# A graph network kernel: dense blocks from unit 2 on, and a twelfth pass

## Chip, cores and metric

The kernel runs on one core of one Trainium2 chip. The metric is the device time of one execution in microseconds; shown is the median of the runs. One further execution is recorded by the hardware profiler, and all rows below are from it.

## The reference

12,500 nodes with 16 features and 412,500 edges (200,000 drawn pairs in both directions and one loop per node), sorted by destination. Two layers, each on a layer-normalised, rectified copy of x and added to x:

```python
h = relu(layernorm(x))
h = relu(h @ pre_w1 + pre_b1) @ pre_w2 + pre_b2          # 16 -> 256 -> 256
msg = relu(h[src] @ conv_w + conv_b)                     # 256 per edge
agg = segment_sum(msg, dst)                              # 256 per node
out = relu(concat([h, agg]) @ post_w1 + post_b1) @ post_w2 + post_b2
x = x + tanh(out)
h = relu(layernorm(x))
x = x + segment_sum(h[dst][dst], src)                    # second layer, 16 per node
```

## The kernel before, in words

**Tiling.** Edges stand in 403 supertiles of 1024 edges (8 tiles of 128), nodes in 98 blocks of 128 and 25 units of 4 blocks (512 nodes). Sixteen supertiles go with each unit, with 3 left over at the end. Messages depend on the source node alone, so the prelude computes them once per node and stores them in `msg_table` in HBM, a row of 768 bfloat16 values (three parts whose sum is the float32 message).

**Per supertile, gathered (sparse).** GpSimd issues 8 indirect DMAs (line 880), each of which gathers 128 message rows of 1536 bytes into one of three slots (two in `gat_f`, one split over `hT` and `x_sb`). TensorE sums them by destination within a window of 64 nodes with one-hot matrices (line 1828, 24 matmuls), ScalarE copies the sums, TensorE turns them (line 1840), VectorE adds them to the frame of the unit in `agg` (line 1457). A gather of supertile o waits until the sums of o - 3 are done.

**Per supertile, always.** VectorE builds one-hots (lines 1443 and 1445), TensorE multiplies them into counts for the second layer (line 1852), ScalarE copies them, SP stores them. A unit has 16 such tasks.

**Dense blocks.** From unit `DENSE_FROM` = 3 on, the first 4 of a unit's 16 supertiles aren't gathered. A block is the 4096 edges of those four; their destinations span less than 136 nodes (`SLOTS`). For each node of it VectorE builds one-hots of its edges' sources (`build_windows`, lines 1473 and 1475; 34 groups for a pair of blocks), TensorE multiplies them into a dense count matrix (line 1863), ScalarE keeps it (line 994, `keep_windows`). A *pass* then multiplies the whole message table (98 blocks, loaded by SP in 28 sub-passes of 3 or 4) with the count matrices of two blocks: `multiply_sub` (line 1878, 588 matmuls of 272 columns), after ScalarE's `stage_sub` (line 1004). `add_block` (line 1500) adds the result to `agg`.

**Order of the work.** No planner: each engine has its own written-out sequence (`unit_between` on VectorE, ScalarE and TensorE, `store_unit` on SP, `gather` on GpSimd), tied by semaphores. Before, pass v (v = 0 to 10) runs in units 2v + 1 and 2v + 2, 28 of their 32 tasks, and makes the blocks of units 2v + 3 and 2v + 4, that is of the pair behind. While it runs, the windows of pass v + 1 are built, but not in the last pass (`more=False`, units 21 and 22). Units 23 and 24 have no pass. Units 5 to 20 are a hardware loop, the others are written out. In each unit w from 3 on the second layer has a round for unit w - 3; the network of a unit (`up_from_agg`, `down_of`) runs in the two units behind it, and VectorE clears its frame in task 1 of unit w + 2 (line 1489). A last part handles the three spare supertiles, unit 24 and the tail of the second layer.

**Prelude.** SP loads the weights in a queue of DMAs, among them one that lists the first destination of each dense tile (line 599, 704 words of 4 bytes; SP waits for it at line 616 and loads it at lines 619 and 623). VectorE finds which edges belong to each slot: 12 sets of 128 windows (`WIN_SETS` = passes + 1), each instruction 12 * 128 elements wide (lines 1341 to 1413), with GpSimd fetching the sets by indirect DMA (lines 843 and 851) from a list that SP packs and stores (lines 655 and 658) and copies seven times with a shift (line 665). Between these stand VectorE's parts of the message computation (lines 1236 and 1242). VectorE then checks its conditions, sets a flag, and copies the first indices (line 1431), which the first gather waits for. If a condition on the edges fails, the flag sends all engines down a general path, tile by tile.

Of the kernel before, what the change touches and what calls it, by code (L numbers as in the profile page):

```python
# [7 lines left out]
P = 128  # L8
# [8 lines left out]
TILES = 8  # L17
# [22 lines left out]
DENSE_FROM = 3  # L40
DENSE = 4
SPARSE = 16 - DENSE
DENSE_PAIRS = (UNITS - DENSE_FROM) // 2
# [11 lines left out]
LIST_ROWS = DENSE_BLOCKS * PACKED // P  # L55
# [14 lines left out]
def gnn_kernel(nc, x, src, dst, dst_flat, pre_w1, pre_b1, pre_w2, pre_b2, conv_w, conv_b,  # L70
# [8 lines left out]
    with ctx:  # L79
# [11 lines left out]
        packed_list = nc.dram_tensor("packed_list", [SHIFTS * DENSE_BLOCKS * PACKED], i32).ap()  # L91
# [115 lines left out]
        def span(first, *shape):  # L207
# [27 lines left out]
        looked = near_words[:, 384:384 + WIN_SETS * P].bitcast(i32).rearrange("p (g n) -> p g n", g=WIN_SETS)  # L235
        firsts_f = near_words[:, 1920:1920 + WIN_SETS * DENSE * TILES].rearrange("p (g n) -> p g n", g=WIN_SETS)
        firsts_c = near_words[:, 2304:2304 + WIN_SETS * DENSE * TILES].rearrange("p (g n) -> p g n", g=WIN_SETS)
        cols = [near_words[:, 2700 + i:2701 + i] for i in range(8)]
        sets = [near_words[:, 2720 + i * WIN_SETS:2720 + (i + 1) * WIN_SETS] for i in range(8)]
        looked_c = acc[:, :, :].rearrange("p b f -> p (b f)")[:, 0:WIN_SETS * P].rearrange("p (g n) -> p g n", g=WIN_SETS)  # L240
        packed = unit_zq[:, :, :].rearrange("p a b -> p (a b)")[:, 256:256 + DENSE_BLOCKS * DENSE * TILES].bitcast(i32)\
            .rearrange("p (b n) -> p b n", b=DENSE_BLOCKS)
        packed_pad = unit_zq[0:DENSE_BLOCKS, 1, 448:448 + 64].bitcast(i32)
        rel, inside, high = (span(6448 + i * 1536, WIN_SETS, P) for i in range(3))
        key_rows, lo_rows = (span(12000 + i * 1536, WIN_SETS, P) for i in range(2))
# [340 lines left out]
        def _(sp):  # L586
# [5 lines left out]
            def load_square(tile, dram, loaded):  # L592
# [23 lines left out]
            sp.wait_ge(firsts_listed, 16)  # L616
# [36 lines left out]
            lists = packed_list[0:DENSE_BLOCKS * PACKED].rearrange("(b e) -> b e", e=PACKED)  # L653
# [9 lines left out]
            for s in range(1, SHIFTS):  # L663
                first = s * LIST_ROWS * P
                sp.dma_start(packed_list[first:first + (LIST_ROWS - 1) * P].rearrange("(p n) -> p n", n=5 * P),
                             packed_list[s * SHIFT:s * SHIFT + (LIST_ROWS - 1) * P].rearrange("(p n) -> p n", n=5 * P))                  .then_inc(shifted, 16)
# [62 lines left out]
            with sp.If(flag_of(sp, 0) < 1):  # L729
# [15 lines left out]
                store_unit(UNITS - 2)  # L745
                store_unit(UNITS - 1)
# [70 lines left out]
        def _(pool):  # L817
# [66 lines left out]
            with pool.If(flag_of(pool, 0) < 1):  # L884
                for o in range(first_gather(5)):
                    gather(o, o % (2 * SLOT))
                with pool.Fori(5, UNITS) as w:
                    for place in range(SPARSE):
                        gather(first_gather(w) + place, place % (2 * SLOT))
# [10 lines left out]
        def _(act):  # L900
# [106 lines left out]
            def copy_windows(x):  # L1007
                act.wait_ge(win_turned, x + 1)
                act.activation(win_key[:, 512 * x:512 * x + 512], ps[:, 6, :], ACT.Copy)
                act.activation(win_lo[:, 512 * x:512 * x + 512], ps[:, 7, :], ACT.Copy).then_inc(win_copied, 1)  # L1010
# [34 lines left out]
            with act.If(flag_of(act, 0) < 1):  # L1045
                copy_windows(0)
                for n in range(16):
# [9 lines left out]
                    if n in (1, 2):  # L1057
# [50 lines left out]
                v = DENSE_PAIRS - 1  # L1108
                for e in range(2):
                    unit_between(2 * v + 1 + e, True, v, e, v % 2, more=False)  # L1110
# [1035 lines left out]
```

## Time and profile before

| what | us |
|---|---|
| median of 3 runs | 3418.21 (3417.91 to 3421.24) |
| the profiled execution | 3410.49 |
| its span in the profile | 3408.8 |
| busy: TensorE, GpSimd, VectorE, ScalarE | 2843.4, 2440.8, 2026.3, 1540.3 |

The span is the time from the first to the last instruction of the profiled execution, 1.7 us less than its own device time. The profiled execution is 7.7 us faster than the median of the others. "L880" is line 880 of the kernel; an instruction's stay on an engine is its busy time; "idle before" is the engine's idle time just ahead of it, with what ended it.

### The profile page before, as it was taken

The numbers are of one execution on the slowest core, as the hardware profiler recorded it, in microseconds if no ns is written. First come the engines' busy times: TensorE is split into PE (matmuls) and PEld (weight loads), VectorE is DVE, ScalarE is ACT, GpSimd is POOL, SyncE is SP. The second block draws the span as 40 slices with busy tenths as digits, with TensorE's granted clock in tenths as the row PEclk, the third lists the DMA queues.
The fourth block names the chain that finished last, engine by engine and source line by source line (L and its number), as shares of the span: only waits on it lengthen the run. The fifth ranks groups of instructions, "written<-read, shape, count | busy, mean of one in ns | idle before, by whom it ended". The sixth has DMA issues, their size and how long they took to land.

```text
span 3408.8 us, 79916 instructions
## 1 busy us (share of the span) xinstructions
PE 2843.4 (83%) x28955; PEld 2156.0 (63%) x28968; DVE 2026.3 (59%) x3326; ACT 1540.3 (45%) x2494; POOL 2440.8 (72%) x2566
## 2 busy tenths in 40 slices
PE   6966677779889889888888898888988888887776
PEld 5844455557667677677667676666766666665454
DVE  7965445456656666666666666666666656445443
ACT  3532344345445455455455455454554554441111
POOL 3247777777777777777777777777777777777773
PEclk9976788899989999999999999999999999997657
DMA  7346777788888888888888898888888888887665
GB/s 192 138 149 166 216 239 235 218 240 268 254 255 265 245 277 266 242 273 272 236 270 273 244 271 267 247 272 248 265 267 243 270 261 255 267 274 184 177 184 146
DMA packets 434614, 812.31 MB, mean 238 GB/s; under 512 B 257842, under 2 KB 260722, under 8 KB 433568
## 3 DMA queue, kind: packets, MB, share of 16 engines
q0 software_dynamic: 162432, 497.45, 49.4%
q1 hardware_dynamic: 255877, 307.17, 30.0%
q8 instruction: 250, 4.10, 0.5%
q10 hardware_dynamic: 15920, 2.48, 0.4%
q14 instruction: 135, 1.11, 0.1%
HBM read 752.85 MB, written 56.63 MB: 237 GB/s over the span
## 4 chain that ended last, share of the span: by engine, by line
POOL 32%; PE 31%; DMA 15%; issue 14%; DVE 4%; ACT 2%; DVEq 1%; SPq 0%; POOLq 0%; ACTq 0%
POOL gat_f L880 20%; PE ps L1878 11%; DMA over<-msg_table 9%; POOL hT L880 6%; POOL x_sb L880 6%; PE ps L1852 5%; PE ps L1828 4%; DMA x_sb<-msg_table,idx 4%; PE ps L2007 2%; PE ps L1863 2%; PE ps L1840 2%; PE ps L1944 1%; ACT over L1004 1%; DMA gat_f<-msg_table,idx 1%; PE ps L1954 1%
## 5 line engine op out<-in xcount | busy, mean ns | idle before, releaser
L880 POOL DMA_INDIRECT gat_f<-msg_table,idx x1680 | 1595.3, 950 | 601.0 <-issue 498.4
L1878 PE MATMUL ps<-over 128*128 128x272 bf16 x6468 | 854.2, 291 | 123.5 <-DMA over<-msg_table 93.8
L1878 PEld LDWEIGHTS ps<-over 128*128 128x128 bf16 x6468 | 647.1, 102 | 304.0 <-issue 90.3
L1457 DVE TENSOR_TENSOR over<-ps,over 128x128 f32 x315 | 92.0, 292 | 1176.1 <-PE ps L1840 1111.5
L1004 ACT ACTIVATE over<-over 128x1088 bf16<-128x1088 uint8 (+1 forms) x308 | 698.0, 2266 | 15.6 <-issue 14.1
L994 ACT ACTIVATE over<-ps 128x392 uint8<-128x392 f32 x748 | 371.2, 496 | 707.3 <-PE ps L1863 704.7
L1852 PE MATMUL ps<-onehots 128*128 128x294 bf16 x3224 | 558.3, 321 | 33.2 <-DVE over L1457 26.0
L1445 DVE TENSOR_TENSOR onehots<-ps,key 128x2352 bf16<-128x2352 int16 x403 | 553.0, 1372 | 0.0
L1443 DVE TENSOR_TENSOR onehots<-ps,slo 128x1024 bf16<-128x1024 f32 x403 | 489.8, 1215 | 5.0 <-DVE over L1489 3.6
L880 POOL DMA_INDIRECT hT<-msg_table,idx x420 | 397.7, 947 | 127.9 <-issue 126.1
L880 POOL DMA_INDIRECT x_sb<-msg_table,idx x420 | 397.6, 947 | 127.9 <-issue 122.8
L1828 PE MATMUL ps<-gat_f,onehots 128*64 128x256 bf16 x5040 | 370.4, 298 | 127.6 <-DMA gat_f<-msg_table,idx 95.7
L1852 PEld LDWEIGHTS ps<-onehots 128*128 128x128 bf16 x3224 | 328.7, 106 | 185.0 <-issue 69.0
L1828 PEld LDWEIGHTS ps<-gat_f,onehots 128*64 128x64 bf16 x5040 | 276.0, 118 | 211.3 <-DMA gat_f<-msg_table,idx 114.5
L978 ACT ACTIVATE sums<-ps 128x256 f32<-128x256 f32 x315 | 121.0, 384 | 494.4 <-PE ps L1828 494.3
L984 ACT ACTIVATE cnt<-ps 128x294 bf16<-128x294 f32 x403 | 169.2, 420 | 369.2 <-PE ps L1852 368.7
L1863 PE MATMUL ps<-over 128*128 128x196 bf16 x1496 | 268.9, 263 | 61.2 <-ACT over L994 33.8
L1473 DVE TENSOR_TENSOR over<-ps,over 128x512 bf16<-128x512 f32 x374 | 256.0, 684 | 73.4 <-PE ps L1863 73.1
L1440 DVE TENSOR_TENSOR onehots<-ps,adj 128x512 bf16<-128x512 f32 x315 | 215.1, 683 | 34.0 <-issue 23.5
L1840 PE MATMUL ps<-fold,sums 128*128 128x64 f32 x1260 | 191.4, 276 | 47.2 <-ACT cnt L984 47.2
L1863 PEld LDWEIGHTS ps<-over 128*128 128x128 bf16 x1496 | 122.5, 100 | 163.9 <-issue 63.6
L1475 DVE TENSOR_TENSOR over<-ps,over 128x784 bf16<-128x784 int16 x374 | 217.0, 580 | 0.0
(233 smaller groups left out, 2478.4 us busy)
## 6 DMA issues: line engine op xcount, KB each, us to landing
over<-msg_table SPq DMA_DIRECT2D x154, 768.0 KB
over<-msg_table SPq DMA_DIRECT2D x154, 576.0 KB
count_table<-cnt SPq DMA_DIRECT2D x403, 73.5 KB
c_batch<-count_table SPq DMA_DIRECT2D x154, 178.5 KB
gat_f<-msg_table,idx POOLq DMA_INDIRECT x1680
msg_table<-onehots SPq DMA_DIRECT2D x24, 768.0 KB, 3.3
hT<-msg_table,idx POOLq DMA_INDIRECT x420
x_sb<-msg_table,idx POOLq DMA_INDIRECT x420
```

Of the source, the lines that this page charges most:

```text
L880: pool.indirect_dma_start(rows_of(i % SLOT, k), None, msg_table, bass.IndirectOffsetOnAxis(ap=idx[:, i, k:k + 1], axis=0))\
L994: act.activation(dense[side][:, slot:slot + GROUP, :].rearrange("p s h -> p (s h)"), ps[:, 5, 0:2 * HILO], ACT.Copy).then_inc(win_kept, 1)
L1004: act.activation(staged[:, q % 2, 0:n, :], dense[side][:, :, first:first + n].rearrange("p s h -> p h s"), ACT.Copy).then_inc(sub_staged, 1)
L1443: dve.tensor_tensor(oh_lo[:, s, :, :], iota_ps[:, 0:P].unsqueeze(1).to_broadcast([P, TILES, P]), slo[:, at].unsqueeze(2).to_broadcast([P, ...
L1445: dve.tensor_tensor(oh_key[:, s, :, :, :], iota_pairs.unsqueeze(1).to_broadcast([P, TILES // 2, CNT, 2]), key[:, at].rearrange("p (k two) ...
L1473: dve.tensor_tensor(oh_win_lo[:, side, :, :], iota_ps[:, 0:P].unsqueeze(1).to_broadcast([P, GROUP, P]), los.unsqueeze(2).to_broadcast([P, ...
L1475: dve.tensor_tensor(oh_win_key[:, side, :, :, :], iota_pairs[:, 0:HILO, :].unsqueeze(1).to_broadcast([P, GROUP // 2, HILO, 2]), keys.rearr ...
L1828: last = pe.matmul(sums_in(s)[side * WINDOW:(side + 1) * WINDOW, :], oh_dst[:, c_s, k + side, :], rows_of(slot, k + side)[:, part * HID:(p ...
L1840: last = pe.matmul(turned[:, half * WINDOW:(half + 1) * WINDOW], sums[:, s, half * P:(half + 1) * P], fold[:, :], start=True, stop=True)
L1852: last = pe.matmul(ps[:, 4, 0:CNT], oh_lo[:, s, k, :], oh_key[:, s, k // 2, :, k % 2], start=(k == 0), stop=(k == TILES - 1))
L1863: last = pe.matmul(ps[:, 5, i * HILO:(i + 1) * HILO], oh_win_lo[:, m % 2, 2 * x + i, :], oh_win_key[:, m % 2, x, :, i], start=True, stop=True)
L1878: last = pe.matmul(ps[:, 1 + half, 0:2 * SLOTS], rows_in[:, q % 2, j, at:at + P], staged[:, q % 2, j, :], start=(q == 0 and j == 0 and par ...
```

## The change

Dense blocks now start at unit 2. The number of blocks is 23 (units 2 to 24), which is odd, so there are 12 passes and 24 places for blocks, the last filled with a copy of unit 24's list. Pass v still runs in units 2v + 1 and 2v + 2, but makes the blocks of units 2v + 2 and 2v + 3. Passes: v = 0 to 11, so units 23 and 24 have one, and windows are built in units 21 and 22 too. The last pass adds one block. Unit 2 has 12 gathered supertiles, not 16; all are 311, not 315. `add_block` moves one task ahead (28 and 29 of the pass's counter, not 29 and 30), and TensorE waits for it at task 14 of a pair's second unit. There are 13 sets of windows, turned in 4 steps.

The diff, with the plain moves of buffers and the renamed slot indices left out:

```diff
-DENSE_FROM = 3
+DENSE_FROM = 2
-DENSE_PAIRS = (UNITS - DENSE_FROM) // 2
+DENSE_UNITS = UNITS - DENSE_FROM
+DENSE_PAIRS = -(-DENSE_UNITS // 2)
 DENSE_BLOCKS = 2 * DENSE_PAIRS
-LIST_ROWS = DENSE_BLOCKS * PACKED // P
+LIST_ROWS = DENSE_UNITS * PACKED // P
...
-            edge_firsts = dst_flat[DENSE_FROM * 16 * SUPER:(DENSE_FROM + DENSE_BLOCKS) * 16 * SUPER]
-            sp.dma_start(first_list.rearrange("(b n) -> b n", n=DENSE * TILES),
-                         edge_firsts.rearrange("(b n e) -> b n e", n=16 * TILES, e=P)[:, 0:DENSE * TILES, 0])\
-              .then_inc(firsts_listed, 16)
+            edge_firsts = dst_flat[DENSE_FROM * 16 * SUPER:UNITS * 16 * SUPER]\
+                .rearrange("(b n e) -> b n e", n=16 * TILES, e=P)[:, 0:DENSE * TILES, 0]
+            listed = first_list.rearrange("(b n) -> b n", n=DENSE * TILES)
+            sp.dma_start(listed[0:DENSE_UNITS, :], edge_firsts).then_inc(firsts_listed, 16)
+            sp.dma_start(listed[DENSE_BLOCKS - 1:, :], edge_firsts[DENSE_UNITS - 1:, :]).then_inc(firsts_listed, 16)
...
-                sp.dma_start(packed_list[first:first + (LIST_ROWS - 1) * P].rearrange("(p n) -> p n", n=5 * P),
+                sp.dma_start(packed_list[first:first + (LIST_ROWS - 1) * P].rearrange("(p n) -> p n", n=2 * P),
...
                 store_unit(2 * v + 2, v, 1, more=False)
-                store_unit(UNITS - 2)
-                store_unit(UNITS - 1)
...
+            link(dve.tensor_scalar(block_of[:, main_sets], block_of[:, main_sets], float(DENSE_UNITS - 1), None, ALU.min))
...
-                    if n in (1, 2):
+                    if n in (1, 2, 3):
                         copy_windows(n)
...
-                        if v is not None and p in (SUBS + 1, SUBS + 2):
-                            add_block(v, p - SUBS - 1, first_gather(w) + sum(of is not None for _, of in tasks_of(w)[:n + 1]) - 1)
+                        if v is not None and p in (SUBS, SUBS + 1) and not (more is False and p > SUBS):
+                            add_block(v, p - SUBS, first_gather(w) + sum(of is not None for _, of in tasks_of(w)[:n + 1]) - 1)
...
-                unit_between(2 * v + 2, v=v, e=1, more=False)
-                unit_between(UNITS - 2)
-                unit_between(UNITS - 1, after=TAIL)
+                unit_between(2 * v + 2, after=TAIL, v=v, e=1, more=False)
...
-                for i in range(4):
+                for i in range(min(4, WIN_SETS - 4 * x)):
...
                         elif n == 14:
+                            if v is not None and e == 1:
+                                pe.wait_ge(dense_added, 2 * v + 1)
                             up_from_agg(w - 1, 0, added=first_gather(w) + (10 if is_dense(w) else 14))
...
-                unit_between(UNITS - 2, 0, DENSE_PAIRS)
-                unit_between(UNITS - 1, 1, DENSE_PAIRS)
```

## Rows read from the trace of the kernel before

**Rows 1.** The page's first part, busy time of the engines.
```profile
PE 2843.4 (83%) x28955; PEld 2156.0 (63%) x28968; DVE 2026.3 (59%) x3326; ACT 1540.3 (45%) x2494; POOL 2440.8 (72%) x2566
```
**Rows 2.** Line 880: duration ns min/median/max, first and last start; then its idle time.
```profile
L880 POOL DMA_INDIRECT gat_f<-msg_table,idx x1680: 942/946/1486, 203.4 to 3350.4; - x187
...
L880 POOL DMA_INDIRECT x_sb<-msg_table,idx x420: 942/946/1376, 228.4 to 3360.4; - x140
...
  issue: 747.3, 2453
...
  PE ps L1828: 17.7, 58
```
**Rows 3.** Line 880 in four stretches: length, busy (count), PEclk, DMA share, GB/s.
```profile
523.80:684.00 160.20, 121.21 (x129) 0.84 0.77 227
2609.30:2850.10 240.80, 182.33 (x192) 0.95 0.86 260
2850.10:3090.90 240.80, 182.28 (x192) 0.96 0.86 257
3090.90:3331.70 240.80, 182.31 (x193) 0.65 0.69 180
```
**Rows 4.** All engines, from clear to clear: units 2, 18, 19, 19-20, 21-22, from 23.
```profile
554.40:716.10 161.70, 118.72 (x942) 82.88 (x940) 78.07 (x137) 60.09 (x101) 122.39 (x129) 0.83 0.76 217
2521.80:2645.10 123.30, 103.56 (x1136) 79.97 (x1135) 75.83 (x128) 58.04 (x97) 93.45 (x99) 0.93 0.84 247
2645.10:2768.20 123.10, 109.26 (x1216) 85.67 (x1216) 76.06 (x130) 67.12 (x105) 93.10 (x99) 0.97 0.88 269
2645.10:2882.50 237.40, 209.11 (x2334) 162.53 (x2332) 149.42 (x252) 124.91 (x199) 179.79 (x190) 0.96 0.87 262
2882.50:3119.00 236.50, 200.12 (x2164) 149.63 (x2160) 114.96 (x190) 89.96 (x129) 178.95 (x189) 0.94 0.84 253
3119.00:3350.00 231.00, 180.65 (x1578) 117.32 (x1578) 112.25 (x183) 35.94 (x101) 174.94 (x185) 0.65 0.70 181
```
**Rows 5.** The page's groups of the pass, of windows and of sums.
```profile
L1878 PE MATMUL ps<-over 128*128 128x272 bf16 x6468 | 854.2, 291 | 123.5 <-DMA over<-msg_table 93.8
...
L1828 PE MATMUL ps<-gat_f,onehots 128*64 128x256 bf16 x5040 | 370.4, 298 | 127.6 <-DMA gat_f<-msg_table,idx 95.7
...
L1863 PE MATMUL ps<-over 128*128 128x196 bf16 x1496 | 268.9, 263 | 61.2 <-ACT over L994 33.8
...
L1473 DVE TENSOR_TENSOR over<-ps,over 128x512 bf16<-128x512 f32 x374 | 256.0, 684 | 73.4 <-PE ps L1863 73.1
...
L1475 DVE TENSOR_TENSOR over<-ps,over 128x784 bf16<-128x784 int16 x374 | 217.0, 580 | 0.0
```
**Rows 6.** Ahead of the first gather, timeline (start, us, line, [idle before]) and SP's wait.
```profile
2.25 1.03 SPq L599 DMA_DIRECT2D first_list<-in_dst_flat  x1
...
SPq L619 <- DMA first_list<-in_dst_flat: 3.0, 1, 3.0
...
55.43 6.94 SPq L655 DMA_DIRECT2D packed_list<-unit_zq  x4
...
69.77 1.02 ACT L946 ACTIVATE onehots<-ps 128x1024 bf16<-128x1024 f32 x1 [4.35 <-DMA msg_table<-onehots]
...
112.94 0.94 POOL L851 DMA_INDIRECT gat_f<-packed_list,gat_f  x1 [0.30 <-issue]
...
173.89 0.95 DVE L1395 TENSOR_SCALAR over<-gat_f 128x1536 int32<-128x1536 int32 x1
...
179.27 1.75 DVE L1398 TENSOR_TENSOR over<-over,gat_f 128x1536 f32<-128x1536 int32 x1
...
203.39 0.94 POOL L880 DMA_INDIRECT gat_f<-msg_table,idx  x1 [89.50 <-DVE idx L1431]
```
**Rows 7.** The tail: a piece of the critical chain, and all engines in a stretch.
```profile
3350.42 12.30 DMA gat_f<-msg_table,idx
...
3360.00:3380.00 20.00, 16.39 (x105) 12.04 (x106) 3.20 (x15) 6.06 (x12) 1.06 (x2) 0.67 0.36 99
```

More of the change, by code:

```diff
@@ L234, in gnn_kernel @@
         firsts = near_words[:, 0:WIN_SETS * DENSE * TILES].bitcast(i32).rearrange("p (g n) -> p g n", g=WIN_SETS)
[L235 to L245, printed above, removed]
+        looked = near_words[:, 416:416 + WIN_SETS * P].bitcast(i32).rearrange("p (g n) -> p g n", g=WIN_SETS)
+        firsts_f = near_words[:, 2080:2080 + WIN_SETS * DENSE * TILES].rearrange("p (g n) -> p g n", g=WIN_SETS)
+        firsts_c = near_words[:, 2496:2496 + WIN_SETS * DENSE * TILES].rearrange("p (g n) -> p g n", g=WIN_SETS)
+        cols = [near_words[:, 2912 + i:2913 + i] for i in range(8)]
+        sets = [near_words[:, 2920 + i * WIN_SETS:2920 + (i + 1) * WIN_SETS] for i in range(8)]
+        looked_c = ta[:, 0:WIN_SETS * P].rearrange("p (g n) -> p g n", g=WIN_SETS)
+        packed = unit_zq[:, :, :].rearrange("p a b -> p (a b)")[:, 208:208 + DENSE_UNITS * DENSE * TILES].bitcast(i32)\
+            .rearrange("p (b n) -> p b n", b=DENSE_UNITS)
+        packed_pad = unit_zq[0:DENSE_UNITS, 1, 448:448 + 64].bitcast(i32)
+        rel, inside, high = (span(6448 + i * 1664, WIN_SETS, P) for i in range(3))
+        key_rows, lo_rows = (span(12000 + i * 1664, WIN_SETS, P) for i in range(2))
         high_i, low_i = high.bitcast(i32), inside.bitcast(i32)
@@ L664, in _ @@
                 first = s * LIST_ROWS * P
-                sp.dma_start(packed_list[first:first + (LIST_ROWS - 1) * P].rearrange("(p n) -> p n", n=5 * P),
-                             packed_list[s * SHIFT:s * SHIFT + (LIST_ROWS - 1) * P].rearrange("(p n) -> p n", n=5 * P))                  .then_inc(shifted, 16)
+                sp.dma_start(packed_list[first:first + (LIST_ROWS - 1) * P].rearrange("(p n) -> p n", n=2 * P),
+                             packed_list[s * SHIFT:s * SHIFT + (LIST_ROWS - 1) * P].rearrange("(p n) -> p n", n=2 * P))                  .then_inc(shifted, 16)
             with sp.Fori(2, GROUPS - 1) as g:
@@ L888, in _ @@
                     for place in range(SPARSE):
-                        gather(first_gather(w) + place, place % (2 * SLOT))
+                        gather(first_gather(w) + place, (DENSE_FROM * DENSE + place) % (2 * SLOT))
                 for o in range(GATHERED, GATHERED + 3):
@@ L1008, in copy_windows @@
                 act.wait_ge(win_turned, x + 1)
[L1009 to L1010 removed]
+                n = min(4, WIN_SETS - 4 * x) * P
+                act.activation(win_key[:, 512 * x:512 * x + n], ps[:, 6, 0:n], ACT.Copy)
+                act.activation(win_lo[:, 512 * x:512 * x + n], ps[:, 7, 0:n], ACT.Copy).then_inc(win_copied, 1)
             def pick_h(side, half_u):
@@ L1107, in _ @@
                             unit_between(4 * r + 2 * side + e + 1, True, 2 * r + side, e, side)
-                v = DENSE_PAIRS - 1
-                for e in range(2):
-                    unit_between(2 * v + 1 + e, True, v, e, v % 2, more=False)
-                unit_between(UNITS - 2)
-                unit_between(UNITS - 1)
+                for v in range(DENSE_PAIRS - 2, DENSE_PAIRS):
+                    for e in range(2):
+                        unit_between(2 * v + 1 + e, True, v, e, v % 2, more=v < DENSE_PAIRS - 1)
                 copy_sums(GATHERED, 0)
@@ L1526, in step @@
                     if not isinstance(o, int) or o + SLOT + 1 < GATHERED + 3:
-                        stage(o + SLOT + 1, ((o if isinstance(o, int) else place) + SLOT + 1) % (2 * SLOT),
+                        stage(o + SLOT + 1, ((o if isinstance(o, int) else DENSE_FROM * DENSE + place) + SLOT + 1) % (2 * SLOT),
                               supertile_of(place + SLOT + 1, w))
@@ L1910, in task @@
                     third = o // SLOT if isinstance(o, int) else SPARSE // SLOT * w + (DENSE_FROM * DENSE + place) // SLOT
-                    sums_of(o, place % 2, (o if isinstance(o, int) else place) % SLOT, third, n % 2)
+                    sums_of(o, place % 2, (o if isinstance(o, int) else DENSE_FROM * DENSE + place) % SLOT, third, n % 2)
                     for m, x in early[1:] or late[:1]:
```

17 lines of the change are left out of this document (8 added, 9 removed).

## The prediction

> **What bounds the kernel now.** The page comes first. TensorE is busy 83% of the span, GpSimd 72% [rows 1]. By shares one would take TensorE. The query on GpSimd's line 880, which issues all gathers of messages, says otherwise: 2520 indirect DMAs, the first at 203.4 us, the last at 3360.4, with nothing ahead of them but "issue" (about 0.3 us each) and 17.7 us for TensorE in 58 times of the same 0.3 us [rows 2]; only the first gather waits long, 89.5 us for VectorE's indices [rows 6]. The engine has a fixed pitch: (3360.4 - 203.4) / 2519 = **1.253 us** per gather of 128 rows, 10.03 us per supertile. The windows of that line show that this pitch holds whatever the others do: 16 supertiles in the 160.2 us of unit 2, and 192 gathers (one more cut by the edge) in each of 240.8 us of units 19 and 20 (pass and windows), 21 and 22 (pass alone) and 23 and 24 (neither) [rows 3]. So a unit of 16 gathered supertiles takes 160 us, one of 12 takes 120 us, and the last two units, which have no pass, are no shorter than the others. That is the key of this case: those two units have TensorE time to give away, and GpSimd has none.
>
> Is TensorE a second bound close behind? In units 19 and 20 it is busy 209.1 of 237.4 us at clock 0.96; in 21 and 22 200.1 of 236.5; from unit 23 to 3350 us 180.7 of 231.0 at clock 0.65 [rows 4]. It is near, but it keeps up: no wait of GpSimd for it is longer than the ordinary issue gap.
>
> **The sum.** The reference is the profiled execution, 3410.49 us with a span of 3408.8; the median of the runs shown is 3418.21, 7.7 us more. I change the execution's terms and add the result to the median.
>
> 1. *Gathers removed.* Unit 2 becomes dense, so 4 supertiles are no longer gathered: GATHERED + 3 falls from 315 to 311, 4 x 8 = 32 indirect DMAs at 1.253 us: **-40.1 us**, on the one queue that sets the end. Unit 2 took 161.7 us from clear to clear (554.4 to 716.1) [rows 4] and becomes a unit of 120. Bounds: -40.1 in full, or less if another engine can't hold the pace (the rivals). Index casts, target one-hots, sums, turns and adds of those 4 go too; all lay beside GpSimd, so they count nothing.
>
> 2. *A twelfth pass.* Pass 11 runs in units 23 and 24, and windows for it are built in 21 and 22. The work, from the groups: multiplications 854.2 / 11 = 77.7 us of TensorE, window products 268.9 / 11 = 24.4 [rows 5]; minus 96 sum matmuls at 370.4 / 5040 = 0.073, 7 us. Net TensorE +95 us. VectorE: 34 x (0.684 + 0.580) = 43.0 us [rows 5]. ScalarE keeps and stages them, also beside GpSimd. All of this turns pair 21/22 into one like 19/20 and pair 23/24 into one like the old 21/22, and both of those models ran at GpSimd's pace [rows 3, 4]. So: **0 us**. The cover is GpSimd's 240 us per pair; without it the price is the first rival's, or the fourth's. Check of the fit: pair 23/24 does 180.7 x 0.65 = 117 us of work at full clock; plus 95 (too much, since the windows are not in this pair) is 212, under 240. The nearest stretch, 19/20, shows 209.1 x 0.96 = 201. The last pair has the grant of 0.65 with the most idle time, the pairs with a pass have 0.94 and 0.96 [rows 4]. Trainium skill, "TensorE: Matmul & The Clock Gate", section on the HAM clock gate: the default state is throttled and activity releases it. By that rule, the trace agrees, the pass itself brings the clock back; were it not so, the sum would be the fourth rival's.
>
> 3. *Places of adds and waits.* The block adds move one step earlier (sub-pass counters 28 and 29 in place of 29 and 30). Their condition, all 28 sub-passes used, is met when TensorE ends task 27, and VectorE's step 28 comes after an add that needs TensorE's turn of task 28. TensorE's new wait in its second unit, at task 14, is for the add that VectorE does in step 12, ahead of the one-hots it builds for task 14; TensorE has waited for these already. **0 us**; if I have the order wrong, some 1 us per pair of idle TensorE, which GpSimd's pace covers; both bounds are 0.
>
> 4. *Ahead of the first gather.* This part isn't covered: the first gather waits for VectorE [rows 6], and whatever VectorE loses moves all that follows. (a) One more list DMA on SP ahead of the weights: the long one issues in 1.03 us [rows 6]; taken 0.7. Its words: 768, not 704; SP issued the long list at 2.3 us, issued 17 more DMAs and then still waited 3.0 us for it [rows 6], to some 15.5; if up to 8 of these 13 us are the words' own, 64 / 704 of them are 0.7. Bounds of the two: 0.5 to 4. (b) Packed stores for 23 units, not 22, with messages queued behind them on SP (ScalarE waits 4.35 us there [rows 6]): 6.94 / 22 = 0.3 for the four issues, and twice that, 0.6, for the two pads and the landings. (c) 13 sets of windows, not 12: ten instructions of 1536 elements stand after 173.9 us, five of 0.95 us and five of 1.75 [rows 6], 13.5 in all, / 12 = 1.1. (d) One more small VectorE instruction, the wider firsts and the two ops on looked words: 0.4. Sum **+3.8 us**, bounds 0.5 (early parts hide) and 8 (each queue delay passed on twice). The Trainium skill, "DMA: Bandwidth & Descriptors", on why a DMA increments its semaphore by 16, has a rule that speaks against this step: a DMA is spread over the largest number of engines up to 16 that divides the outer dimension on both sides. By it the list of 22 rows had 11 engines and the list of 23 has one, and so have the two small pads; no row here shows engines. What it would cost is the second rival. Two more indirect DMAs on GpSimd cost 1.25 each, but its second batch ends at 113.9 and VectorE asks for it at 173.9 [rows 6]: hidden by 60 us. The seven shifted copies carry 4.5% more bytes, before any message store of group 2; in (b). The fourth turning of windows falls in unit 0, where GpSimd takes 160 us and the others have the work of a unit without a pass: 0.
>
> 5. *Tail.* From the last gather's issue (3360.4) to the end are 48 us. One landing of 12.3 us lies in it, beside the tail's loads, then TensorE at clock 0.67, busy 16.4 of 20 us [rows 7]. Pass 11 ends at task 11 of unit 24, seven tasks before the end, and TensorE catches up in them. SP's new condition for the tail loads is met by then. **0 us**, bounds -5 (a higher clock in some 25 us of TensorE) and +4 (TensorE still behind).
>
> Total: -40.1 + 3.8 = -36.3; 3418.2 - 36.3 = **3381.9 us**.
>
> **The rivals.**
> - *TensorE or the sub-block loads set the pace in the last four units.* Units 18 and 19 took 123.3 and 123.1 us from clear to clear [rows 4], 3 above the pace, so TensorE was falling behind within its three supertiles of slack, and regained it after. With windows now built in 21 and 22 the lighter pair comes two units later. If four units ran at 123.2 with no slack left: 4 x (123.2 - 120.3) = +12, 3394 us; with unit 2 disturbed as well up to 3397. Against: 21/22 starts as 19/20 did. Chance 0.13.
> - *Slower: the list of 23 rows crawls.* If its 704 words, there some 13 us after issue [rows 6], have about 6 us of their own and take 11 times as long on one engine, the weights and the edges behind it on SP's queue come 60 us later, all work ahead of the first gather with them: -37 + 60, 3441 us. It decides from about 40 us on; below that it only eats the gain. Against: the rows show one time for a queue of many DMAs, not the list's share; what they show could be the weights' time. Chance 0.04. The rule named in step 4 is the only thing that speaks for it.
> - *VectorE takes GpSimd's time.* If each added window build kept GpSimd from issuing, 43.0 us would come back: 3425, about no change. Against: the same 240.8 us with builds and without [rows 3]. The Trainium skill, "SBUF — State Buffer", section "Who interferes with whom", has the two share a port pair under an exclusive lock, and says that descriptor writing blocks under VectorE's two-port modes; that would speak against more VectorE work, though it exempts a tensor_tensor. No row here shows such a stall. Chance 0.02.
> - *Pass 11 doesn't fit in units 23 and 24.* If the clock stayed at 0.65, 212 us of work would take 326, 86 over the pace: 3468 us. It decides once the granted clock is below 212 / 240 = 0.88 there. Against: every stretch with a pass has 0.93 or more after unit 2 [rows 4]. Chance 0.01.
> - *The change doesn't do what it says:* a condition on the sorted edges fails for unit 2's block or for the doubled last block and the flag sends everything down the general path, far slower. The windows of 136 nodes must hold 4096 edges of about 33 per node, 124 nodes. Chance 0.01.
>
> **How the numbers follow.** The forecast has 0.79: 3381.9, with 3374 (head nearly free, tail 5 shorter) to 3390 from its own bounds. The first rival takes the upper end to 3397, and I leave 3 below for the runs' own spread: 3371 to 3397. A measurement of this kernel can tell about 0.2%, 6.8 us, from no change. Faster by more: 0.79 + 0.13 = 0.92; the same: 0.02; slower: 0.04 + 0.01 + 0.01 = 0.06.
>
> **What would show it.** Right: line 880 has 2488 gathers at 1.25 us, first at about 207 us, last near 3324; clears 120 us apart for unit 2; in units 21 to 24 GpSimd's waits for TensorE stay at 0.3 us; TensorE's clock in 23 and 24 rises from 0.65 to over 0.9; the span beyond the last gather stays near 48 us. Wrong: waits of several us on line 880 for TensorE, above all in units 21 to 24, a pitch above 1.26, or a first gather after 212; one after 240 would be the list's.

## The result and the profile after

The changed kernel takes **3402.97 us** (median of 4 runs, 3395.71 to 3403.36), the kernel before, run beside it, 3418.82 (4 runs, 3417.91 to 3421.24): ratio 0.9947, 95% interval 0.9936 to 0.9959. That is 16 us faster, where 36 were forecast; the time lies above the range of 3371 to 3397. The profiled execution took 3395.71 us with a span of 3393.9, 14.9 less than the span before.

The page of the kernel after, its first part, TensorE's clock by slices and the groups that changed:

```profile
PE 2841.8 (84%) x29569; PEld 2189.2 (65%) x29582; DVE 2058.4 (61%) x3384; ACT 1623.5 (48%) x2588; POOL 2412.4 (71%) x2536
...
PEclk9986788999999999999999999999999999999996
...
L1876 PE MATMUL ps<-over 128*128 128x272 bf16 x7056 | 927.8, 290 | 146.0 <-DMA over<-msg_table 108.6
```

Gathers are still on line 880; line 1876 after is 1878 before, 1826 is 1828, 827 sets up the biases. TensorE's total is what it was (2843.4) [rows 1]: the pass cost 73.6 us and gathered sums went. The clock no longer falls in the last slices, only in the last one of all.

The view of line 880, after (compare [rows 2]):

```profile
L880 POOL DMA_INDIRECT gat_f<-msg_table,idx x1664: 942/946/1494, 227.2 to 3344.0; - x185
L880 POOL DMA_INDIRECT hT<-msg_table,idx x412: 942/946/1521, 247.2 to 3319.0; - x138
L880 POOL DMA_INDIRECT x_sb<-msg_table,idx x412: 942/946/1429, 252.2 to 3324.0; - x138
...
  issue: 735.5, 2414
  DVE idx L1431: 89.5, 11
  PE ps L1826: 19.2, 63
```

2488 gathers, the first at 227.2 us, the last at 3344.0: (3344.0 - 227.2) / 2487 = 1.253 us, the same pitch. No wait for TensorE on this line is longer than the ordinary gap of 0.3 us. Cut the span in three at the first and the last gather and the account closes:

| piece | before | after | difference |
|---|---|---|---|
| to the first gather | 203.4 | 227.2 | +23.8 |
| first to last gather | 3157.0 | 3116.8 | -40.2 |
| last gather to the end | 48.4 | 49.9 | +1.5 |
| span | 3408.8 | 3393.9 | -14.9 |

So the gain is there in full and 24 us of it are given back **before the first gather**. The timeline of SP's queue at the start, after (start, us, line):

```profile
2.23 0.85 SPq L602 DMA_DIRECT2D first_list<-in_dst_flat  x1
3.13 26.56 SPq L603 DMA_DIRECT2D first_list<-in_dst_flat  x1
29.73 0.58 SPq L594 DMA_DIRECT2D gat_f<-in_conv_w  x1
30.36 0.46 SPq L594 DMA_DIRECT2D gat_f<-in_post_w  x1
30.86 0.47 SPq L606 DMA_DIRECT2D b<-in_pre_b  x1
31.38 0.47 SPq L607 DMA_DIRECT2D gat_f<-in_conv_b  x1
```

Line 602 is the list of 23 rows, and its own issue looks harmless, 0.85 us. The long row is the one behind it: line 603, a list of 32 words, sits 26.56 us on SP's queue, and every weight load stands behind it. Before, the list took 1.03 us [rows 6] and the next load followed at once. That line 603 waits for the list ahead to drain is an inference, for no row shows when the list was through. What the trace shows is that the DMA engines have next to nothing to do meanwhile. All engines in a piece of that time, after (the last two numbers are DMA share and GB/s):

```profile
14.00:20.00 6.00, 0.00 (x0) 0.00 (x0) 5.16 (x9) 0.00 (x0) 0.00 (x0) 1.00 0.12 0
```

and before, where the loads had followed at once (the share adds up the time of packets, which overlap, so it can pass 1):

```profile
6.00:9.00 3.00, 0.00 (x0) 0.00 (x0) 0.00 (x0) 0.00 (x0) 0.00 (x0) 1.00 1.41 174
```

GpSimd shows the same delay. Its wait, after, against 14.2 us for the same tile before:

```profile
POOL gat_f L827 <- DMA gat_f<-in_conv_b: 40.2, 1, 40.2
```

26.0 us late at that point, of which 2.2 are made up again by the first gather.

All engines in units 21 and 22 and in the last two units, after (us, busy and count of each engine, clock, DMA share, GB/s; compare [rows 4]):

```profile
2882.50:3119.00 236.50, 204.52 (x2222) 156.59 (x2222) 139.72 (x238) 118.38 (x187) 179.19 (x189) 0.95 0.86 256
3119.00:3340.00 221.00, 187.74 (x2072) 141.40 (x2071) 109.48 (x179) 86.51 (x122) 167.36 (x177) 0.94 0.87 260
```

With the twelfth pass the last units have the clock of the others, 0.94 in place of 0.65, and GpSimd keeps its pace (167.36 busy us for 177 instructions).

### The profile page after: what moved, and what is told of

Read it like the earlier page. It is cut to its first block, busy times and chain, and to the rows that moved or that the text cites. A ratio compares the mean times of both kernels' runs of the same rounds, so it can differ in the third digit from the quotient of the medians.

```text
span 3393.9 us, 81985 instructions
## 1 busy us (share of the span) xinstructions
PE 2841.8 (84%) x29569; PEld 2189.2 (65%) x29582; DVE 2058.4 (61%) x3384; ACT 1623.5 (48%) x2588; POOL 2412.4 (71%) x2536
## 4 chain that ended last, share of the span: by engine, by line
PE 36%; POOL 24%; DMA 19%; issue 12%; DVE 4%; ACT 3%; SPq 1%; DVEq 1%; ACTq 0%; POOLq 0%
POOL gat_f L880 17%; PE ps L1876 14%; DMA over<-msg_table 13%; PE ps L1850 5%; PE ps L1826 5%; DMA gat_f<-msg_table,idx 4%; POOL x_sb L880 4%; POOL hT L880 3%; PE ps L2005 2%; PE ps L1861 2%; PE ps L1838 2%; ACT over L1004 2%; PE ps L1942 2%; PE ps L1952 1%; PE ps L1933 1%
## 5 line engine op out<-in xcount | busy, mean ns | idle before, releaser
L880 POOL DMA_INDIRECT gat_f<-msg_table,idx x1664 | 1575.0, 947 | 593.1 <-issue 493.0
L1876 PE MATMUL ps<-over 128*128 128x272 bf16 x7056 | 927.8, 290 | 146.0 <-DMA over<-msg_table 108.6
L1876 PEld LDWEIGHTS ps<-over 128*128 128x128 bf16 x7056 | 702.9, 102 | 344.1 <-issue 119.3
L994 ACT ACTIVATE over<-ps 128x392 uint8<-128x392 f32 x816 | 404.3, 496 | 788.1 <-PE ps L1861 785.3
L1004 ACT ACTIVATE over<-over 128x1088 bf16<-128x1088 uint8 x336 | 761.2, 2265 | 16.0 <-issue 14.5
L1850 PE MATMUL ps<-onehots 128*128 128x294 bf16 x3224 | 533.6, 311 | 36.2 <-DVE over L1457 29.2
L1826 PE MATMUL ps<-gat_f,onehots 128*64 128x256 bf16 x4992 | 346.1, 286 | 130.7 <-DMA gat_f<-msg_table,idx 130.6
L1861 PE MATMUL ps<-over 128*128 128x196 bf16 x1632 | 290.8, 261 | 66.9 <-ACT over L994 41.0
L1473 DVE TENSOR_TENSOR over<-ps,over 128x512 bf16<-128x512 f32 x408 | 278.9, 684 | 71.3 <-PE ps L1861 71.3
L1861 PEld LDWEIGHTS ps<-over 128*128 128x128 bf16 x1632 | 132.6, 99 | 175.6 <-issue 67.6
L1475 DVE TENSOR_TENSOR over<-ps,over 128x784 bf16<-128x784 int16 x408 | 236.4, 579 | 0.0
```

The source lines that it names most:

```text
L880: pool.indirect_dma_start(rows_of(i % SLOT, k), None, msg_table, bass.IndirectOffsetOnAxis(ap=idx[:, i, k:k + 1], axis=0))\
L994: act.activation(dense[side][:, slot:slot + GROUP, :].rearrange("p s h -> p (s h)"), ps[:, 5, 0:2 * HILO], ACT.Copy).then_inc(win_kept, 1)
L1004: act.activation(staged[:, q % 2, 0:n, :], dense[side][:, :, first:first + n].rearrange("p s h -> p h s"), ACT.Copy).then_inc(sub_staged, 1)
L1473: dve.tensor_tensor(oh_win_lo[:, side, :, :], iota_ps[:, 0:P].unsqueeze(1).to_broadcast([P, GROUP, P]), los.unsqueeze(2).to_broadcast([P, ...
L1475: dve.tensor_tensor(oh_win_key[:, side, :, :, :], iota_pairs[:, 0:HILO, :].unsqueeze(1).to_broadcast([P, GROUP // 2, HILO, 2]), keys.rearr ...
L1826: last = pe.matmul(sums_in(s)[side * WINDOW:(side + 1) * WINDOW, :], oh_dst[:, c_s, k + side, :], rows_of(slot, k + side)[:, part * HID:(p ...
```

## The experiments

Two questions: is the list's shape the cause of the late head (the head is all that lies ahead of the first gather), and would the rest then be as forecast? In each run, "first" is the start of the first gather, "last" that of the last, and "lost" what the stretch between is longer than 1.2533 us times the number of gathers less one; all three are from the one profiled execution. Kernels of a group ran on one chip beside the same runs of the kernel before (median 3417.39 in the first group, 3418.13 in the second, 3412.72 in the third).

**First group: the list.** e1 is the changed kernel with the 23 rows as two DMAs, 22 and 1:

```diff
-            sp.dma_start(listed[0:DENSE_UNITS, :], edge_firsts).then_inc(firsts_listed, 16)
+            sp.dma_start(listed[0:DENSE_UNITS - 1, :], edge_firsts[0:DENSE_UNITS - 1, :]).then_inc(firsts_listed, 16)
+            sp.dma_start(listed[DENSE_UNITS - 1:DENSE_UNITS, :], edge_firsts[DENSE_UNITS - 1:, :]).then_inc(firsts_listed, 16)
```

> The changed kernel with its list of 23 rows written as a DMA of 22 rows and one of 1 row, all else as changed. Theory A (a list of 23 rows goes to one DMA engine, and SP and the weights stand behind it): SP's issue after the list falls from 26.6 us to about 1, the first gather comes at 204 to 207 us instead of 227.2, the time falls by 20 to 23 us, to about 3381 in the median. Rival B (the extra DMA as such, or 768 words instead of 704, is what costs): one more DMA, so the first gather stays at 227 or later, time 3403 or more. Rival C (windows and VectorE work of the 13th set): nothing changes, 227 us.

e2 is the kernel **before**, whose 22 rows go as 19 and 3, and e3 the same with 13 and 9; both issue one DMA more and copy the same words:

```diff
-            sp.dma_start(first_list.rearrange("(b n) -> b n", n=DENSE * TILES), ...
+            sp.dma_start(listed[0:19, :], firsts_of[0:19, :]).then_inc(firsts_listed, 16)
+            sp.dma_start(listed[19:, :], firsts_of[19:, :]).then_inc(firsts_listed, 16)
```

> The kernel before, with its list of 22 rows written in two DMAs of 19 and 3 rows; nothing else. Theory A: 19 has no divisor up to 16 but 1, so 608 words go to one engine; by 26.6 us for 736 words, SP's next issue is blocked for some 22 us, the first gather moves from 203.4 to some 220 to 225 us, the time rises by 17 to 22 us. Rivals B and C: at most 1 us more.

> The kernel before, with its list of 22 rows in two DMAs of 13 and 9 rows; the control of the run with 19 and 3. Theory A: 13 and 9 engines share the words, so the first gather stays within 2 us of 203.4 and the time within 2 us of before. Rival B (a second list DMA costs by itself): the same delay as with 19 and 3.

e5 is e1 with four weight and bias loads put ahead of the list's DMAs on SP:

> The changed kernel with the list split 22 + 1 as in the first run, and all its DMAs moved on SP behind the loads that the fusing of the weights waits for. Theory A with the words in the weights' way even when spread: the weights land earlier than 16.8 us after the start, by 2 to 6 us, and the first gather comes at 200 to 204 us; time 3377 to 3381. Rival D (the weights are slow by themselves, the words cost nothing when spread): the same as the run with the split alone, within 1 us.

| | median (range), us | ratio to before | first | lost |
|---|---|---|---|---|
| e1, 22 + 1 | 3389.99 (3380.48 to 3393.24) | 0.9916 [0.9901, 0.9931] | 206.3 | 20.3 |
| e2, before, 19 + 3 | 3436.56 (3435.13 to 3437.16) | 1.0058 [1.0043, 1.0073] | 225.3 | -0.2 |
| e3, before, 13 + 9 | 3414.58 (3409.47 to 3423.87) | 0.9994 [0.9983, 1.0005] | 202.1 | 10.7 |
| e5, e1 with loads first | 3385.41 (3376.73 to 3389.81) | 0.9904 [0.9888, 0.9920] | 203.9 | 18.3 |

The same rows of SP's timeline in e1, whose 22 rows are line 602:

```profile
2.23 1.03 SPq L602 DMA_DIRECT2D first_list<-in_dst_flat  x1
3.31 0.85 SPq L603 DMA_DIRECT2D first_list<-in_dst_flat  x1
4.21 0.71 SPq L604 DMA_DIRECT2D first_list<-in_dst_flat  x1
4.96 0.59 SPq L594 DMA_DIRECT2D gat_f<-in_conv_w  x1
```

and in e2, where 19 rows are line 601:

```profile
2.25 0.84 SPq L601 DMA_DIRECT2D first_list<-in_dst_flat  x1
3.14 20.55 SPq L602 DMA_DIRECT2D first_list<-in_dst_flat  x1
23.73 3.72 SPq L593 DMA_DIRECT2D gat_f<-in_conv_w  x1
```

The cause of the late head is shown from both sides. One row taken out of the list brings the first gather from 227.2 to 206.3; 19 rows in one DMA put the delay into the kernel before, which has nothing else of the change, and cost it 19.2 us. It isn't one DMA more (e3 has that too, and no delay), nor the number of words (704 words in 22 rows are quick, 608 in 19 slow). Rows of 22, 13 and 9 go fast, 23 and 19 slow. The Trainium skill, "DMA: Bandwidth & Descriptors", section "Why a DMA increments its semaphore by 16 and not by 1", states a rule that sorts them so: a DMA runs on the largest number of engines up to 16 that divides the slowest dimension longer than 1 on both sides. By it 22 rows have 11 engines, 13 have 13, 9 have 9, and the primes 19 and 23 have one. The traces agree in which lists are slow, and in a DMA share of 0.12 while SP stands (0.12 and 0.13 in e2 too); engines they don't name.

The size: from the list's issue to the end of the blocked one are 27.5 us for 736 words (2.23 to 29.69) and 21.4 for 608 (2.25 to 23.69), 35 to 37 ns per word of 4 bytes. An estimate from this: eleven engines with 64 words each would be through in about 2.4 us. No run shows that. In the kernel before, SP could use the list only at 15.5 us, after a wait of 3.0 us for it [rows 6], and how these 13 us divide between the words and the loads beside them stays open.

e5 puts the loads first, and GpSimd's wait for the bias falls from 18.7 us in e1 to 7.4, 11.3 us less, where I had expected the weights 2 to 6 us earlier. The first gather comes only 2.4 us earlier. So the list does stand in the weights' way even when it is quick (rival D is out), but most of that is hidden. The median is above my 3377 to 3381, for the reason that follows.

But e1 fell short of what I expected of it. Its head is as expected, its tail too (47.9), its median is 3389.99 and not 3381, and 20.3 us are lost between first and last gather. GpSimd's waits in e1:

```profile
POOL hT L881 <- PE ps L1827: 19.7, 15, 5.8
...
POOL gat_f L828 <- DMA gat_f<-in_conv_b: 18.7, 1, 18.7
POOL gat_f L881 <- PE ps L1827: 15.9, 40, 1.6
```

and the largest of them in GpSimd's timeline:

```profile
1582.47 0.95 POOL L881 DMA_INDIRECT gat_f<-msg_table,idx  x1 [0.30 <-issue]
1589.18 0.94 POOL L881 DMA_INDIRECT hT<-msg_table,idx  x1 [5.76 <-PE ps L1827]
```

A gather waits here until TensorE has done the sums of three supertiles ahead: the wait of the first rival, that was nowhere in the profile of the change. It lies in the middle, though (nearly all of it between 1460 and 2081 us, about supertile 125 to 185 of 311), not in units 21 to 24. In e5 it goes on to 3039 us, with 1.6 and 1.4 us at one gather each behind 2900. e3, a kernel without the change, has it as well: 10.7 lost, 7.0 of the waits at two gathers, at 2826 and 2840 us.

**Second group: whose wait is that?** Either the added pass, or a second bound (TensorE) that lies so close behind GpSimd that any kernel of the family touches it in some executions. e4 is e1 without pass 11 and its windows; unit 24's dense supertiles are then missing from the output:

```diff
-                with pe.Fori(2, DENSE_PAIRS - 1) as v:
+                with pe.Fori(2, DENSE_PAIRS - 2) as v:
...
-                v = DENSE_PAIRS - 1
+                v = DENSE_PAIRS - 2
...
+                unit_between(UNITS - 2, 0, DENSE_PAIRS - 1)
+                unit_between(UNITS - 1, 1, DENSE_PAIRS - 1)
```

> The list split 22 + 1, and pass 11 left out with its windows in units 21 and 22 (unit 24's block of 4 supertiles is missing from the sums); units 23 and 24 run without a pass as in the kernel before. Theory A (GpSimd's issue pitch sets the time, the twelfth pass is hidden): GpSimd still issues 2488 gathers at 1.253 us; the time stays within 3 us of the split alone, the clock in the last two units falls back to about 0.65. Rival E (the pass and its windows cost what is missing from the forecast after the split, some 8 us): 6 to 12 us faster than the split alone.

e9 is e1 with the third of the messages' three parts left out of all dense multiplications (196 matmuls fewer in each pass; its output lacks that part):

```diff
-                    for part in range(PARTS):
+                    for part in range(PARTS - 1):
```

> The list split 22 + 1, with the third of the three parts left out of the dense multiplication (392 matmuls a pass instead of 588, so the dense sums lose their last bits). Theory G (TensorE is a second bound close behind: it falls up to some 18 us behind the gathers and then GpSimd waits for it, 7 to 20 us in an execution): the waits for TensorE on the gather line go to the issue gap, the time falls to what GpSimd's pitch alone gives, 206.3 + 2488 x 1.2533 + 50 + 2 = 3376 us, and the runs lie within 4 us of each other. Theory A alone (GpSimd's pitch and nothing else): no change against the split, 3390.

e7 is e1 with 32 more indirect DMAs on GpSimd among the gathers of supertiles 8 to 39, each of one word per partition:

```diff
+                    if 8 <= o < 40:
+                        pool.wait_ge(near_loaded, 16 * (12 + o - 8))
+                        pool.indirect_dma_start(rho_i[:, 0:1], None, dst_flat[:].rearrange("(r n) -> r n", n=1), ...
```

> The list split 22 + 1, and 32 further indirect DMAs of 4 bytes per partition (512 bytes each) on GpSimd, one behind each of supertiles 8 to 39. Theory A (the pitch of GpSimd's issue is the bound, whatever a DMA moves): 32 x 1.25 = 40 us slower than the split alone, about 3430 us. Rival F (bytes or TensorE set the pace, GpSimd's issue only looks full): under 5 us slower, since they move 16 KB in all.

e6 is the changed kernel, with the list written tile by tile (32 outer, 23 inner) in one DMA:

```diff
-            sp.dma_start(listed[0:DENSE_UNITS, :], edge_firsts).then_inc(firsts_listed, 16)
+            sp.dma_start(listed[0:DENSE_UNITS, :].rearrange("b n -> n b"), edge_firsts.rearrange("b n -> n b")).then_inc(firsts_listed, 16)
```

> The changed kernel with the list of 23 rows written by one DMA still, but with the 32 tiles as the outer dimension on both sides (32 x 23 words). Theory A (the outer dimension on both sides sets how many DMA engines share the words): 32 is divisible by 16, all engines share them; SP isn't blocked, the first gather is at 203 to 207 us and the time that of the split, about 3390. If only the number of words or of DMAs counted: 227 us and 3403.

| | median (range), us | ratio to before | first | lost |
|---|---|---|---|---|
| e4, no pass 11 | 3381.75 (3373.06 to 3393.74) | 0.9896 [0.9875, 0.9917] | 205.6 | 20.1 |
| e9, two parts | 3373.91 (3372.70 to 3375.12) | 0.9875 [0.9859, 0.9891] | 206.2 | 0.6 |
| e7, 32 issues more | 3421.68 (3416.13 to 3433.45) | 1.0016 [1.0002, 1.0030] | 205.2 | 0.1 |
| e6, list by tile | 3381.91 (3375.33 to 3389.89) | 0.9893 [0.9875, 0.9912] | 202.7 | 16.0 |

(For e7 the 32 added are counted among the issues.)

e9's waits for the same releaser as in e1:

```profile
POOL gat_f L881 <- PE ps L1827: 11.0, 36, 0.3
...
POOL x_sb L881 <- PE ps L1827: 3.0, 10, 0.3
```

That the loss is a wait for TensorE is read from e1's rows, and e9 agrees: take work from TensorE alone, and the waits are gone, the lost time is 0.6, and the runs, which had spread over 13 us in e1, agree within 2.4. By itself e9 doesn't settle it, since e11 (below), with all the work, does the same.

e4 says where the loss isn't: without the twelfth pass the profiled execution loses 20.1 us all the same, none of it over 0.6 at one gather after 2450 us. How much of e1's loss is the pass's stays open. e4's median is 8.2 us below e1's, inside the 6 to 12 that I had expected of rival E and outside the 3 of theory A. But e6, in e4's own group and with all the work, has the same median, with a first gather 2.9 us earlier. The ratios of e4 and e1 differ by 0.0020, with intervals that overlap: anything from nothing to some 15 us.

e4 also shows what the pass does to the clock. Without it, in units 23 and 24 (columns as in [rows 4]):

```profile
3180.00:3300.00 120.00, 84.03 (x786) 52.98 (x788) 56.19 (x92) 16.92 (x49) 90.90 (x96) 0.72 0.71 179
```

The granted clock is 0.72, where the same stretch of e1, with the pass, has 0.96 and TensorE is busy 106.05 us.

e7 shows the other bound. 32 indirect DMAs that fetch 512 bytes each stretched the gathers' line by 32 pitches, 40.1 us, so the pitch is a price per instruction, not for the bytes. Their rows:

```profile
L890 POOL DMA_INDIRECT rho_i<-in_dst_flat,base_i x32: 940/944/1422, 295.2 to 644.4; - x32
```

0.944 us each, as a gather of 196,608 bytes (0.946), with the same gap of 0.3. The median is 32 us above e1's, less than 40, as the waits for TensorE, 38.9 us in e1, are 0.3 each again in the profiled execution. That isn't shown to come from the slower GpSimd: the added DMAs all lie before 645 us and e1's stalls behind 1460, and that execution is the fastest of ten that spread over 17 us.

e6 shows that the list can go in one quick DMA too, with all its 736 words: the first gather is at 202.7. Its median of 3381.91 is below the 3390 that I had expected, with 16.0 us lost.

**Third group.** e10 is the kernel before with the third part left out as in e9. e11 puts e6 and e5 together, on the changed kernel with all its work: the list by tile, behind the four loads. e12 is the changed kernel again, unaltered.

> The kernel before, with the third part left out of the dense multiplication (392 matmuls a pass, not 588; the dense sums lose their last bits). Theory G (TensorE is a second bound close behind, before the change too, and costs the 7 to 8 us between the profiled execution of 3410.5 and the median of 3418): the waits for TensorE vanish, all executions lie at 3408 to 3412 us. If before has only GpSimd's pitch as its bound and the spread has another source: 3418 as before, with the same spread.

> The changed kernel with the list of 23 rows by tile (32 x 23 words, on all engines) and behind the loads that the fusing of the weights waits for. First gather at 200 to 204 us (203.9 with the split moved there, 202.7 by tile in the old place), so without waits for TensorE 3370 us; with the 7 to 15 us of such waits that the others showed, a median of 3377 to 3385. It should be the fastest that computes everything.

> The changed kernel as it is, once more, beside the two others on one chip. First gather at 227 us; 3396 us without waits for TensorE, a median near 3403; if the waits for TensorE are no less with a late start than with an early one, up to 3410.

| | median (range), us | ratio to before | first | lost |
|---|---|---|---|---|
| e10, before, two parts | 3411.62 (3407.88 to 3415.71) | 0.9994 [0.9983, 1.0004] | 201.7 | 0.4 |
| e11, list by tile, later | **3372.47** (3371.33 to 3373.67) | 0.9880 [0.9866, 0.9894] | 202.1 | 1.9 |
| e12, the change again | 3397.83 (3394.76 to 3399.31, 4 runs) | 0.9956 [0.9940, 0.9972] | 227.6 | 1.8 |

e10: less work for TensorE gives the kernel before nothing that can be told. Its runs spread over 8 us, those of the kernel before in that group (18 runs) over 18. Four of its twelve lie above the 3408 to 3412 of theory G, so some of the spread has a source that this doesn't remove. e12 repeats the late head in another session: 40.4 us of wait for the bias where the change had 40.2. One further execution of e12 took 9146.08 us and is left out of its median, range and ratio; only its mean granted clock of 1.00 is recorded beside it (0.93 in the four others), so its cause stays open.

**e11 is the fastest kernel that computes everything**, 40 us below the kernel before of its group, 25 below the change (e12). SP's start and GpSimd's waits in it:

```profile
4.83 0.71 SPq L606 DMA_DIRECT2D first_list<-in_dst_flat  x1
5.59 0.63 SPq L607 DMA_DIRECT2D first_list<-in_dst_flat  x1
6.27 3.82 SPq L612 DMA_DIRECT2D w_unit<-in_pre_w  x8
```

```profile
POOL gat_f L880 <- PE ps L1826: 10.7, 35, 0.3
...
POOL hT L880 <- PE ps L1826: 3.9, 11, 0.9
```

Its first gather comes 1.3 us before that of the kernel before (e10, with the head of the kernel before, has 201.7 and not 203.4, so such a difference is within what one head varies). With the list out of the way the rest of the added head is hidden or paid by the earlier loads.

Its median is below the 3377 to 3385 that I had expected: its profiled execution met no long stall of TensorE (1.9 lost), as had the change's (0.1 below zero) and e12's (1.8), and by their times the other four didn't either. e1, e5 and e6, with the same work after the head, lost 16 to 20. None of these three ran in the third group, and e11 ran only there, so the chip or the hour is a rival to the order of the loads that no run here excludes.

What starts a stall? All engines in two stretches of e1, each with a stall (columns as in [rows 4]):

```profile
1500.00:1620.00 120.00, 107.64 (x1185) 84.60 (x1181) 74.33 (x127) 63.26 (x103) 85.69 (x91) 0.93 0.88 257
...
1980.00:2100.00 120.00, 108.62 (x1187) 84.54 (x1185) 71.21 (x123) 64.33 (x101) 85.89 (x91) 0.93 0.89 259
```

and in e11 the same two, and the one ahead of them:

```profile
1380.00:1500.00 120.00, 108.93 (x1183) 84.76 (x1184) 71.17 (x120) 64.87 (x98) 90.75 (x97) 0.93 0.88 259
...
1500.00:1620.00 120.00, 103.16 (x1162) 79.71 (x1160) 80.58 (x137) 62.79 (x104) 91.06 (x96) 0.98 0.88 262
...
1980.00:2100.00 120.00, 107.70 (x1196) 83.26 (x1194) 80.16 (x134) 61.99 (x107) 90.79 (x96) 0.99 0.89 262
```

Where e1 stalls, TensorE is busy about 108 of 120 us at a granted clock of 0.93, and GpSimd issues 91 gathers. Such a mean doesn't make a stall: e11 has the same 109 us at 0.93 from 1380 to 1500 us, and its gathers go on at their pitch (GpSimd busy 90.75 us). The order of events within a stall tells more. TensorE's timeline ahead of the gather at 1589.18 in e1:

```profile
1573.01 2.95 PE L1877 MATMUL ps<-over 128*128 128x272 bf16 x24
...
1581.16 4.26 PE L1877 MATMUL ps<-over 128*128 128x272 bf16 x18 [1.81 <-DMA over<-msg_table]
```

and all engines in three pieces of that time:

```profile
1568.00:1576.00 8.00, 6.96 (x95) 5.53 (x92) 4.57 (x8) 5.65 (x9) 6.09 (x7) 1.00 0.93 280
1576.00:1581.00 5.00, 3.10 (x58) 2.41 (x56) 3.59 (x6) 3.26 (x5) 3.78 (x4) 0.91 0.84 244
1581.10:1585.40 4.30, 4.24 (x20) 2.85 (x20) 4.13 (x12) 0.00 (x0) 1.89 (x2) 0.50 0.98 300
```

From 1576 to 1581 us TensorE is busy 3.10 of 5 us; the longest of its waits, 1.81 us, is for a load of the message table. Then the granted clock is 0.50, the lower of its two levels (1.2 GHz, where 1.00 is 2.4), and matmuls of line 1877 take 237 ns each in place of 123. The gather was due at 1583.7, when the clock had already fallen. So the lower clock came first and the stall behind it. The same holds for the other long stall (due at 2075.1 us, clock 0.50 from 2072). In the profiled executions of e1, e3, e4, e5 and e6, 19 gathers waited 2.5 us or more for TensorE, and each time the clock had been down to about 0.50 at some point of the 14 us before the gather was due; of all moments between 1400 and 2600 us only about a third have that. (Shorter waits don't all have it: one of 1.9 us in e4 and one of 2.1 us in e6 came at a clock of 1.00.)

A fall alone isn't enough. Of the 1200 stretches of 1 us from 1400 to 2600 us, the clock is at 0.6 or less in 121 in e1, but also in 110 in e12, 82 in e11 and 72 in the change, which lost next to nothing. e9 has 0.93 over 1400 to 2100 us, as e1 has, and no stall, but it also has less to do. And the loads of the message table are a rival that nothing here tests: TensorE stood 151.4, 145.2 and 160.9 us for them in e1, e5 and e6, and 108.6, 116.5 and 138.7 in the change, e11 and e12. No experiment held the clock or these loads fixed, so the chain "wait, lower clock, stall" is read from the order of events and isn't proven as a cause.

## Why the prediction was wrong, step by step

- **What bounds the kernel: right.** GpSimd's line at 1.253 us per issue, before and after, and in e2, e7, e9 and e11 to within 2 us of the whole stretch. That TensorE is "near, but keeps up" was right of the two profiles; the runs of the same family show that it doesn't keep up in every execution.
- **Step 1, -40.1: right.** Measured -40.2.
- **Step 2, the twelfth pass at 0: right in the changed kernel.** No wait over 0.3 us; multiplications +73.6 us (I took 77.7), windows 290.8 - 268.9 = 21.9 (24.4); the clock rose from 0.65 to 0.94 by the pass itself (0.72 again in e4, without it), so the fourth rival fell. Whether the pass has a part in e1's loss is open (e4).
- **Step 3, moved adds at 0: right** as far as can be seen; there is no new wait on GpSimd.
- **Step 4(a) failed.** "One more list DMA on SP ... taken 0.7" and "64 / 704 of them are 0.7", bounds 0.5 to 4 for the two. The runs show about 21 us in the place of these 1.4: e1, with the 22 rows apart, has 206.3 where the change has 227.2. I scaled the list's time by its words and let it run beside the queue. What counts is the number of rows and what it divides by (22, 13, 9 and 32 quick, 23 and 19 slow), and that the next DMA of the queue stood still behind such a list, for 26.56 and 20.55 us.
- **Steps 4(b) to (d), +2.4: right in size.** e1's first gather is at 206.3 against 203.4 before, +2.9, with two list issues more in it (0.85 and 0.71), which leaves 1.3. Kernels with the same head differ by as much (e1, e4, e7 and e9 have 205.2 to 206.3, the kernel before and e10 203.4 and 201.7), so it can't be told nearer.
- **Step 5, tail at 0, bounds -5 and +4: right**, +1.5.
- **The rivals.** The second one, the crawling list, is what happened, in a smaller size. I had the rule beside the row and gave it 0.04 and a price of 60 us, since I put 6 us on the 704 words and multiplied by 11. The mechanism was right and both its weight and its size were off: by the estimate above the list's own share on eleven engines is some 2.4 us, not 6, and one engine makes it 26, not 66. At its real size it doesn't turn the sign, it only eats the gain. I had written that case down, and given it no chance at all and no place in the range. The first rival, TensorE's pace, was not in the change's profile, but is in e1's, at 20 us, in other units than I had said. That the change's profiled execution met none of it, where e1's met 20 us, is luck as far as is known. VectorE's and the general path's didn't show in the median; against VectorE's speaks the pitch, unchanged with 58 instructions more.
- **The marks** that I had given did their work: 2488 gathers, the clock and the clears of unit 2 (122.2 us apart) were right, and "a first gather after 212" pointed at the head, though I had kept the list for "one after 240".

## What to carry to other kernels

When an edit changes a DMA's outer count, factor the old and the new count before anything else: 22 to 23 rows cost about 21 us, more than half of the 40 that the removed gathers gave, and the long row in the trace is the DMA behind it. Price such a step from both ends of the rule (all engines or one) and let the case in between have its chance. And where a second engine lies close behind the bound (TensorE is busy 88% of 1400 to 2100 us in e1, and as much before), take the gain from several executions: one profile may show none of its stalls, the next 20 us of them.

## What the runs showed of the hardware that was not expected

- A list of scattered words with 23 or 19 rows took 35 to 37 ns per 4-byte word, and the next DMA on the same queue stood on SP meanwhile (26.56 and 20.55 us), with a DMA share of 0.12 to 0.13. Such words in rows of 22, 13, 9 or 32 held nothing up: the DMA behind took 0.63 to 0.85 us.
- An indirect DMA costs GpSimd 0.944 us and 0.3 to the next one, with 4 bytes per partition as with 1536.
- Runs of kernels that compute everything spread over 13 us (e1) or over 2.3 (e11), with the same work behind the head. In the five profiled executions that lost 10 us or more, the loss is waits for TensorE. The 19 longest of these waits each came behind a fall of TensorE's clock to its lower level. Why such a fall makes a stall in one execution and not in the next stays open.
